# A decoder layer: in the last head, VectorE normalises the tokens of k and ScalarE those of q

### Which function is being tuned?

```python
q = silu(causal_dwconv(q, qconv_w, qconv_b))
k = silu(causal_dwconv(k, kconv_w, kconv_b))
q = layernorm(q.reshape(Bs, Ls, H, DK), qn_w, qn_b)
k = layernorm(k.reshape(Bs, Ls, H, DK), kn_w, kn_b)
...
S = (1.0 - b) * S + b * (v_t[..., :, None] * k_t[..., None, :])
o_t = jnp.einsum('bhvk,bhk->bhv', S, q_t)
...
o = o * gate
return o @ Wo
...
x = x + _L0_attn_ref(_layernorm(x, axis=-1), ...)
x = x + _L0_xattn_ref(_layernorm(x, axis=-1), ctx_1024, ...)   # a softmax over energies of the context
x = x + _L0_ffn_ref(_layernorm(x, axis=-1), ...)
```

### What was edited?

In the last head alone, VectorE normalises the two units of k with `tensor_scalar`, under a semaphore of its own (`k_normed`), and ScalarE those of q. The units are transposed back in the order 0, 2, 1, 3 and receive their affine in that order. The scores of sequence 0 come ahead of the first projections of the head before. VectorE's first `add_unit` now stands before the scan, and the two `context_max` stand between the products with the decay instead of ahead of the scan.

```diff
+LAST_OUT = (1, 3, 2, 4)
...
-                    act.wait_ge(t_full, units(g, k, 8, 4 + u + 1))
+                    n = LAST_OUT[u] if (g, k) == (NG - 1, G - 1) else u + 1
+                    act.wait_ge(t_full, units(g, k, 8, 4 + n))
...
-            normalise(g, k, range(2 * NCH))
-            affine(g, k, range(2 * NCH))
+            normalise(g, k, (0, 1))
+            affine(g, k, (0, 2, 1, 3))
             gated_high(g, k - 1, 1)
             context_exp(range(G))
...
             head_factors(g, k)
             gated_out(g, k - 1, 1)
+            dve.wait_ge(rstd_ready, H)
+            for u in (2, 3):
+                dve.wait_ge(t_full, 8 * (H - 2) + 4 + u + 1)
+                for t in range(u * G, (u + 1) * G):
+                    ins = nc.vector.tensor_scalar(tok[:, t * P:(t + 1) * P], t_ring[u][:, t % G * P:(t % G + 1) * P],
+                                                  rstd[:, t:t + 1], nmr[:, t:t + 1], ALU.mult, ALU.add)
+                ins.then_inc(k_normed, 1)
+            add_unit(g, k, 0)
+            head_decay(g, k)
+            add_unit(g, k, 1)
+            decayed(g, k, (0, 1))
             context_max(0)
+            decayed(g, k, (2,))
             context_max(1)
-            head_decay(g, k)
-            add_unit(g, k, 0)
-            add_unit(g, k, 1)
-            decayed(g, k, range(B))
+            decayed(g, k, (3,))
...
-                    pe.wait_ge(t_drained, units(g, k, 8, u + 1))
+                    if (g, k) == (NG - 1, G - 1) and u > 1:
+                        pe.wait_ge(k_normed, u - 1)
+                    else:
+                        pe.wait_ge(t_drained, units(g, k, 8, u + 1))
...
-                    pe.wait_ge(t_drained, units(g, k, 8, 7 + b // BPC))
+
+                    if (g, k) == (NG - 1, G - 1):
+                        pe.wait_ge(t_drained, units(g, k, 8, 4 + 2 * (b // BPC)))
+                    else:
+                        pe.wait_ge(t_drained, units(g, k, 8, 7 + b // BPC))
                     pe.wait_ge(c_drained, c_scores(g, k) + (b - 1))
...
             energies(1)
-            to_features(g, k, (0, 1))
+            to_features(g, k, (0, 2))
             project_out(g, k, (1,))
-            to_features(g, k, (2, 3))
+            to_features(g, k, (1, 3))
+            scores(g, k, (0,))
             project_last(0, 0)
             project_last(0, 1)
-            scores(g, k, range(B))
+            scores(g, k, (1, 2, 3))
             outputs(g, k, (0,))
```

### What did one profiled run look like?

One profiled execution on the slowest core, in us unless ns is written; L12 is line 12 of the kernel. 1 busy time (PEld: TensorE's weight loads), 2 busy tenths in 40 slices (PEclk: granted clock), 3 DMA queues, 4 the chain that ended last, 5 costly groups with the idle time before them and its releaser, 6 DMA issues.

```text
span 573.1 us, 9971 instructions
## 1 busy us (share of the span) xinstructions
PE 554.8 (97%) x3406; PEld 487.2 (85%) x3406; DVE 428.9 (75%) x1046; ACT 396.9 (69%) x782; POOL 292.9 (51%) x194
## 2 busy tenths in 40 slices
PE   7889999999999999999999999989899999999997
PEld 4588899989989999899899898878678888888887
DVE  7679989988998999899989998988966633323333
ACT  3889988879879788788797887776654434333431
POOL 0445746736656567366565673420021665556552
PEclk9999999999999999999999999999999999999999
DMA  6312032032031130230212202210010433333321
GB/s 199 89 68 84 0 121 85 1 121 83 2 121 47 38 121 2 84 114 8 85 51 71 83 1 102 84 29 2 1 56 6 165 130 93 102 129 129 99 76 73
DMA packets 18002, 42.31 MB, mean 74 GB/s; under 512 B 4737, under 2 KB 6529, under 8 KB 17953
## 3 DMA queue, kind: packets, MB, share of 16 engines
q1 hardware_dynamic: 17952, 41.69, 21.8%
HBM read 40.47 MB, written 1.21 MB: 73 GB/s over the span
## 4 chain that ended last, share of the span: by engine, by line
PE 85%; DVE 8%; ACT 4%; issue 1%; DMA 1%; POOL 0%; SPq 0%; DVEq 0%; ACTq 0%; POOLq 0%
PE bank L1354 21%; PE bank L1356 20%; PE bank L1355 20%; PE bank L1350 14%; PE bank L1498 5%; PE bank L1486 4%; ACT tok L678 2%; DMA x<-in_x 1%; DVE stats L979 1%; DVE stats L1059 1%; ACT values L588 1%; DVE x L1195 1%; DVE x L1344 0%; DVE raw L1078 0%; DVE xT_lo L994 0%
## 5 line engine op out<-in xcount | busy, mean ns | idle before, releaser
L1354 PE MATMUL bank<-xT_lo,w_hi 128*128 128x512 f32 x320 | 133.2, 416 | 3.0 <-POOL w_lo L446 1.5
L1356 PE MATMUL bank<-xT_hi,w_hi 128*128 128x512 f32 x320 | 125.7, 393 | 0.0
L1355 PE MATMUL bank<-xT_hi,w_lo 128*128 128x512 f32 x320 | 125.1, 391 | 0.0
L466 POOL TENSOR_TENSOR gated_lo<-gated,gated_hi 128x512 fp32r<-128x512 f32 x30 | 38.7, 1290 | 116.3 <-ACT gated_hi L698 112.6
L678 ACT ACTIVATE tok<-bank,nmr,rstd 128x128 f32<-128x128 f32 x256 | 91.2, 504 | 2.0 <-DVE nmr L974 2.0
L1354 PEld LDWEIGHTS bank<-xT_lo,w_hi 128*128 128x128 f32 x320 | 60.2, 188 | 16.6 <-DVE conv L1078 3.2
L1356 PEld LDWEIGHTS bank<-xT_hi,w_hi 128*128 128x128 f32 x320 | 60.0, 188 | 13.5
L461 POOL TENSOR_TENSOR raw<-tap,raw 128x506 f32<-128x506 f32 x32 | 62.0, 1937 | 17.9 <-DVE raw L1078 13.9
L461 POOL TENSOR_TENSOR conv<-tap,conv 128x506 f32<-128x506 f32 x32 | 61.9, 1936 | 15.6 <-DVE conv L1078 15.6
L1355 PEld LDWEIGHTS bank<-xT_hi,w_lo 128*128 128x128 f32 x320 | 60.4, 189 | 9.0
L1059 DVE BATCH_NORM_STATS2 stats<-bank 128x6 f32<-128x128 f32 x256 | 56.3, 283 | 14.7 <-PE bank L1486 14.7
(11 more groups left out here) (186 smaller groups left out, 1398.1 us busy)
## 6 DMA issues: line engine op xcount, KB each, us to landing
obet<-obet_rows SPq DMA_DIRECT2D x16, 768.0 KB, 4.4
w_raw<-in_w SPq DMA_DIRECT2D x22, 384.0 KB, 5.0
tap<-route_rows SPq DMA_DIRECT2D x16, 512.0 KB, 4.2
w_raw<-in_w SPq DMA_DIRECT2D x12, 256.0 KB, 2.9
wv_raw<-in_wv SPq DMA_DIRECT2D x8, 256.0 KB, 4.7
wo_raw<-in_wo SPq DMA_DIRECT2D x8, 256.0 KB, 4.9
w_raw<-in_w SPq DMA_DIRECT2D x12, 128.0 KB, 2.1
x<-in_x SPq DMA_DIRECT2D x2, 512.0 KB, 4.7
```

Source lines behind the costliest of these rows:

```text
L466: nc.gpsimd.tensor_tensor(gated_lo[:, cc], gated[:, c * N:(c + 1) * N], gated_hi[:, cc].bitcast(F32), ALU.subtract).then_inc(gated_lo_read ...
L1354: nc.tensor.matmul(o, l_hi, r_lo, start=start, stop=False, skip_group_check=loose)
L1355: nc.tensor.matmul(o, l_lo, r_hi, start=False, stop=False, skip_group_check=loose)
L1356: return nc.tensor.matmul(o, l_hi, r_hi, start=False, stop=stop, skip_group_check=loose)
```

### How fast was the old version?

| What | Value |
|---|---|
| Median of three runs | 576.59 us |
| Profiled execution | 574.93 us, span 573.1 us |
| TensorE matmul busy | 554.8 us, 97% |
| VectorE, ScalarE, GpSimd busy | 75%, 69%, 51% |
| Granted TensorE clock | 9 or more tenths in every slice |
| Waits of the transposes back (L1498) for ScalarE's normalised tokens, 350 to 410 us | 1.3 us in 3 waits, longest 0.7 |
| Four statistics of 128x128 out of PSUM on VectorE (L1059), at 372.49 us | 0.88 us |
| Four exponentials of the context on ScalarE (L740) | 387.08 to 389.01 us |

### What was expected?

The order between heads, not one engine, was taken to bound the kernel. VectorE finishing its second addition at 384.1 us would put first outputs at 387.0, 1.05 us earlier, giving 575.5 us against 576.59 (range 574.3 to 576.7).

### Faster or slower?

The kernel needs nearly the same time, 0.32% less.

The changed kernel takes 574.22 us, the median of seven runs (574.10 to 575.89), against 576.46 us of the kernel before beside it (seven runs, 575.05 to 576.75). The ratio is 0.9968 with a 95% interval of 0.9954 to 0.9983, so 0.32% faster. The profiled execution took 574.10 us, with a span of 572.3 us against 573.1 us.

What follows compares the result with a forecast made beforehand.

Steps and rivals of the forecast that it cites:

- The forecast of 1.05 us: Last head: the first outputs would start at about 387.0 instead of 388.06 us, 1.05 us earlier.
- VectorE's line: Last head, VectorE from 377.4 us: normalisations, addition, scan and second addition would end at 384.1 us and become the limit.
- TensorE waits there: Last head: second scores would wait for VectorE's second addition until 384.1 us, though TensorE could begin near 383.6 us.
- Eight normalisations on VectorE: Last head: eight would cost about 1.7 us, by four statistics of 128x128 from PSUM in 0.88 us.
- The scan: Last head, VectorE, between the two additions: it would take 3.80 us, from the profile before.
- From the end of the second addition to the outputs: Last head: scores 0.75, decay product 0.6, two maxima 0.77, decay product 0.6, hand-overs some 0.1 us.
- Its affines: Last head, ScalarE: the affines would end near 382.7 instead of 385.2 us.
- The first four exponentials: ScalarE, behind later maxima: they would still end at about 388.3 against 389.0 us, so nothing is lost.
- The way to a slower kernel: VectorE's normalisations cost twice the estimate: outputs 0.65 us later than before, 577.2 us; slower by over 0.3%: chance 0.06.

Runs made afterwards that it cites:

- second series: The changed kernel once more with nothing edited, beside the kernel before: ratio 0.9987 (0.9975 to 0.9999), median 575.75 us.

### Why was the prediction right in its mechanism, and where it missed?

**The main cause.** In the last head of the kernel before, ScalarE normalised sixteen tiles of tokens in 5.71 us and TensorE waited for them three times, 1.3 us in all, while VectorE later stood idle for 2.00 us ahead of its first product with the decay. The change gives half of the normalisations to VectorE, and TensorE's wait for them is down to 0.31 us. The first outputs of the head start at 387.28 instead of 388.06 us, and all behind is shifted by that: the span falls from 573.1 to 572.3 us. Timeline of the kernel before, where the transposes back wait for the normalised tokens:

```profile
378.14 1.27 POOL L472 TENSOR_TENSOR wo_lo<-wo_raw,wo_hi 128x512 fp32r<-128x512 f32 x1
378.43 0.66 PE L1498 MATMUL bank<-ident,tok 128*128 128x128 f32 x4 [0.31 <-ACT tok L678]
...
379.83 0.66 PE L1498 MATMUL bank<-ident,tok 128*128 128x128 f32 x4 [0.74 <-ACT tok L678]
...
382.63 0.66 PE L1498 MATMUL bank<-ident,tok 128*128 128x128 f32 x4 [0.28 <-ACT tok L678]
```

What shows the cause, as the distance of the first outputs from the start of the last step of the norm factors (`nmr`), beside the median of the executions in which the clock did not fall (a mean granted clock of 0.999 or 1.0; their number is in brackets):

| Kernel | `nmr` to first outputs, us | Against before | Undisturbed executions, us | Against before |
|---|---|---|---|---|
| Before | 11.40 | | 575.02 (11) | |
| Changed | 10.61 | -0.79 | 574.15 (3) | -0.87 |
| Changed, but ScalarE normalises all | 12.09 | +0.69 | 575.71 (4) | +0.69 |
| Changed, but maxima ahead of the scan | 11.63 | +0.23 | 575.15 (5) | +0.13 |
| Changed, but VectorE normalises 4 tiles of 8 and the other 4 are left out | 9.68 | -1.72 | 573.35 (6) | -1.67 |

In the seven executions of each kernel that gave the result, the same comparison is 574.22 (6) against 575.11 us (3), 0.89 us less. The two columns agree to 0.1 us: what the outputs gain or lose, the kernel gains or loses. Two parts of the change are needed. With ScalarE keeping all normalisations in the new order, the kernel is slower than before; with the maxima back ahead of the scan, the gain is used up. Not tested is whether the split needs TensorE's new order, or the addition ahead of the scan: neither was taken back alone.

**The forecast of 1.05 us.** It was that VectorE's line (normalisations, addition, scan, second addition) becomes the limit, that TensorE waits there ahead of the scores of sequence 1, and that the outputs start at 387.0 us. The line is the limit and the wait is there, 0.69 us long; the outputs started at 387.28 us, 0.78 instead of 1.05 us earlier. Two terms of the sum were mis-sized, in opposite directions:

- Eight normalisations on VectorE were put at 1.7 us, by the statistics over tiles of the same size in the same memory. They took 2.55 us (377.38 to the next start at 379.93), 0.32 us apart where the statistics are 0.2 us apart. The step that missed is the borrowing of a price from another instruction. This one also reads two operands of one column each and writes 128 elements instead of 6; which of it costs the time, no run shows.
- The scan was put at 3.80 us, as it stood before. It took 3.35 us, and 3.27 us to the next start (380.53 to 383.80). Its row of before was swollen: a GpSimd subtraction ran from 378.14 to 379.41 us, and the scan that started at 378.83 had 0.58 us of it left beside it. In the changed kernel no GpSimd instruction runs when the scan starts.

Together they cost 0.3 us more than the sum had. From the end of the second addition to the outputs the forecast was 2.9 us, and 2.90 us were measured (384.38 to 387.28).

**ScalarE.** Its affines were forecast to end near 382.7 us and ended at 382.88. The first four exponentials of the context's softmax were forecast to end at 388.3 and ended at 388.94 us, 0.6 us late, since the second maximum came only at 387.14 to 387.89 us. As forecast that cost nothing: the weights of the softmax wait for the reciprocal at 389.55 us, behind the gating.

**The way to a slower kernel.** The one that was named is that the normalisations out of PSUM cost VectorE twice the 1.7 us. They cost one and a half times 1.7 us, and the shorter scan paid for most of the rest.

**The time.** The forecast was 575.5 us in a range of 574.3 to 576.7, with 0.70 on a move within 0.3%. The measured median of 574.22 us is just below the range, and the ratio of 0.9968 a little beyond 0.3%, with an interval (0.9954 to 0.9983) on both sides of it. The same kernel run again gave 0.9987 (0.9975 to 0.9999). There are no executions of it between 574.33 and 575.64 us: they lie below or above, with a mean granted clock of 0.999 or 1.0 below and 0.996 or 0.997 above. In the series of seven, six executions of the changed kernel and three of the kernel before lay in their lowest group; in the later series it was three of twelve and 11 of 35. Within a group the change takes off 0.7 to 0.9 us, 0.12 to 0.15%, and that is the change's. The forecast was 1.05 us, so it is somewhat less, as the shift of the outputs is. The rest of the first ratio is how the executions were spread over the groups, which was luck: the same kernel had six of seven in its lowest group and then three of twelve. The forecast took the 1.5 us between repetitions for scatter, and missed that it is a step that can shift a median by itself.

### What carries over to other kernels?

When work is handed to an engine that is idle in one stretch, add up that engine's whole line to the next hand-over, in the new order, and move what nobody waits for yet behind the hand-over: here two maxima that hold the engine for 1.3 us decide whether a split that is worth 0.8 us is worth anything. Take the price of an instruction from a row of the same kind, and look at what the neighbours did during that row before reusing it. For a gain of 0.1 to 0.3%, compare executions with the same mean granted clock, or the spans of two traces taken at the same one, before a ratio of medians is believed.

### What did the runs show of the hardware?

**A step of 1.6 us from TensorE's clock.** The profiled execution with the maxima ahead of the scan had one fall, the second profiled execution of the changed kernel none. Table of the stretches from 40 to 50 us (TensorE, its weight loads, VectorE, ScalarE, GpSimd, granted clock, DMA share, GB/s), first with the maxima ahead of the scan:

```profile
40.00:45.00 5.00, 2.77 (x21) 2.33 (x20) 4.69 (x14) 4.20 (x13) 2.62 (x3) 0.97 0.01 2
45.00:50.00 5.00, 5.00 (x21) 4.00 (x20) 4.33 (x2) 4.71 (x11) 5.00 (x2) 0.69 0.00 0
```

And the changed kernel, second series:

```profile
40.00:45.00 5.00, 2.77 (x23) 2.33 (x22) 4.72 (x13) 4.20 (x13) 2.69 (x3) 1.00 0.01 2
45.00:50.00 5.00, 5.00 (x30) 4.21 (x30) 5.00 (x6) 5.00 (x13) 5.00 (x2) 1.00 0.00 0
```

TensorE is busy for the same 2.77 of 5 us ahead of it in both; in one the granted clock then falls and in the other it does not. The program is the same up to there. The stretch from 46 to 47 us, and one matmul that starts in it, first with the maxima ahead of the scan:

```profile
46.00:47.00 1.00, 1.00 (x3) 0.72 (x3) 1.00 (x1) 1.00 (x4) 1.00 (x2) 0.50 0.00 0
46.16 0.63 PE L1368 MATMUL bank<-xT_hi,w_hi 128*128 128x512 f32 x1
```

And the changed kernel, second series:

```profile
46.00:47.00 1.00, 1.00 (x9) 0.83 (x7) 1.00 (x1) 1.00 (x5) 1.00 (x2) 1.00 0.00 0
46.09 0.39 PE L1370 MATMUL bank<-xT_hi,w_hi 128*128 128x512 f32 x1
```

The granted clock is 0.50 there, the level of 1.2 GHz, against 1.00, the level of 2.4 GHz, and a matmul of 128x512 takes 0.63 instead of 0.39 us. In every stretch of 5 us from 50 to 570 us both traces have a mean granted clock of 1.00, and by `nmr` the one with the fall is 1.60 us behind (378.30 against 376.70 us).

The mean clock of an execution tells the groups apart: for the changed kernel 0.999 or 1.0 at 574.2 us and 0.996 or 0.997 at 575.8 us. Other kernels here have a third group with 0.993 or 0.994, some 3.1 us above their lowest (578.1 against 575.0 us for the kernel before). No execution of that group was traced; that the clock fell twice in it is a guess from the distance.

**Scan and GpSimd take turns.** A GpSimd subtraction of 128x512 usually takes 1.27 us. Started at 378.04 us, behind a scan of 377.87 us, it took 4.33 us; started 1.62 us into a scan, it took 2.79 us; in the changed kernel, started 0.4 us ahead of the scan's end, 1.46 us. In all three it ended 1.06 or 1.07 us behind the scan's end. The scan kept to 3.34 to 3.43 us in those cases. Where GpSimd had started first, it is the scan that is longer: by 0.45 us before the change (3.80 against 3.35 us), with 0.58 us of GpSimd's instruction left. So whoever comes second waits for most of what the first has left. The Trainium skill says so too, in "SBUF — State Buffer", section "Who interferes with whom": a VectorE instruction with two inputs in SBUF contends with a GpSimd instruction that reads SBUF, and it is the order of issue that decides who blocks. The traces agree, with the 4.33 and the 3.80 us above. The 15 scans of the heads ahead of the last one, in the kernel before, all start inside a GpSimd instruction and take 3.85 to 4.05 us: a price of some 3.8 us is the usual one in this kernel, and the undisturbed 3.35 us the exception.

**A normalisation out of PSUM on VectorE.** One `tensor_scalar` of 128x128 with two operands of one column takes 0.40 us, 0.32 us apart. The Trainium skill, "VectorE: DVE Perf Modes", section "The TRN2 errata — SBUF-src ops pay a fixed extra latency per instruction", has 120 cycles and one for each element (without a faster mode) at 0.96 GHz for PSUM to SBUF, which is an estimate of 0.26 us for 128 elements. The trace differs, with 0.40 us, and the measurement decides. ScalarE needs 0.36 us for each of the same tiles (5.71 us for 16), so the two engines are near equals here.
